# Attention values: high and low v side by side in one product of 65 columns, halves added on VectorE

## The diff under test

For seven of the eight (query tile, head) slots of a group, `v_hi` (33 columns with the ones) and `v_lo` (32 columns) lie side by side in one tile, and one matmul of 65 columns against `p_hi` replaces two of 33 and 32 columns. `p_lo` times `v_hi` is added to the first 33 columns as before. The high and the low half then stand apart in PSUM; a slot takes 66 columns of the bank. The eighth slot, for which the bank has no room at that width, keeps its three matmuls. `heads_out` gets a copy (32 columns of the eighth slot) and a sum over pairs (seven slots, 448 numbers in, 224 out) between the reciprocal and the multiplication, which now reads SBUF. The bank is declared free after the sum (`pv_free`), not after the multiplication (`o_r`).

```diff
+VBOTH = VW + DH
+SLOT_W = 2 * VW
+SLOTS = TT * HPG
...
-        v_hi = sb("v_hi", [P, TT, HEADS, VW], F16)
-        v_lo = sb("v_lo", [P, TT, HEADS, DH], F16)
+        v_both = sb("v_both", [P, TT, HEADS, VBOTH], F16)
+        v_hi, v_lo = v_both[:, :, :, 0:VW], v_both[:, :, :, VW:VBOTH]
...
-        rden = sb("rden", [P, TT, HPG])
+        rden = sb("rden", [P, SLOTS])
+        o_sum = sb("o_sum", [P, SLOTS * DH])
...
                     if j == 0 and (g > 0 or live(att - 1)):
-                        pe.wait_ge(o_r, nth(att, GROUPS, g) if g else nth(att - 1, GROUPS, GROUPS))
+                        pe.wait_ge(pv_free, nth(att, 2 * GROUPS, 2 * g) if g else nth(att - 1, 2 * GROUPS, 2 * GROUPS))
                     for t in range(TT):
-                        dst = PV[:, (t * HPG + j) * VW:(t * HPG + j + 1) * VW]
+                        slot = t * HPG + j
+                        both = slot < SLOTS - 1
+                        dst = PV[:, slot * SLOT_W:slot * SLOT_W + (VBOTH if both else VW)]
                         for k in range(TT):
                             ph = p_hi[:, h % (BEHIND + 1), k, t * P:(t + 1) * P]
-                            pe.matmul(dst, ph, v_hi[:, k, h, :], start=(k == 0), stop=False)
-                            pe.matmul(dst[:, 0:DH], ph, v_lo[:, k, h, :], start=False, stop=False)
-                            mm = pe.matmul(dst, p_lo[:, h % (BEHIND + 1), k, t * P:(t + 1) * P], v_hi[:, k, h, :],
+                            if both:
+                                pe.matmul(dst, ph, v_both[:, k, h, :], start=(k == 0), stop=False)
+                            else:
+                                pe.matmul(dst, ph, v_hi[:, k, h, :], start=(k == 0), stop=False)
+                                pe.matmul(dst[:, 0:DH], ph, v_lo[:, k, h, :], start=False, stop=False)
+                            mm = pe.matmul(dst[:, 0:VW], p_lo[:, h % (BEHIND + 1), k, t * P:(t + 1) * P], v_hi[:, k, h, :],
                                            start=False, stop=(k == TT - 1))
...
                 dve.wait_ge(pv_done, nth(att, HEADS, HPG * (g + 1)))
-                pv = PV[:, 0:TT * HPG * VW].rearrange("p (t j w) -> p t j w", t=TT, j=HPG)
+                last = (SLOTS - 1) * SLOT_W
+                pv = PV[:, 0:last].rearrange("p (s b w) -> p s w b", b=2, w=VW)
+                total = o_sum[:, :].rearrange("p (s d) -> p s d", d=DH)
...
-                dve.reciprocal(rden[:, :, :], pv[:, :, :, DH]).then_inc(rden_r, 1)
-                dve.wait_ge(rden_r, nth(att, GROUPS, g + 1))
-                dve.tensor_tensor(o_sb[:, g % 2, :, :].rearrange("p t (j d) -> p t j d", j=HPG), pv[:, :, :, 0:DH],
-                                  rden[:, :, :].unsqueeze(3).to_broadcast([P, TT, HPG, DH]), ALU.mult
+                dve.reciprocal(rden[:, :], PV[:, DH:last + VW:SLOT_W]).then_inc(rden_r, 1)
+                dve.tensor_copy(total[:, SLOTS - 1, :], PV[:, last:last + DH]).then_inc(pv_free, 1)
+                dve.tensor_reduce(total[:, 0:SLOTS - 1, :], pv[:, :, 0:DH, :], AX, ALU.add).then_inc(pv_free, 1)
+                dve.wait_ge(pv_free, nth(att, 2 * GROUPS, 2 * (g + 1)))
+                dve.tensor_tensor(o_sb[:, g % 2, :, :].rearrange("p t (j d) -> p (t j) d", j=HPG), total,
+                                  rden[:, :].unsqueeze(2).to_broadcast([P, SLOTS, DH]), ALU.mult
                                   ).then_inc(o_r, 1)
```

More of the change, by code:

```diff
@@ L348, in adaln_ffn_kernel @@
         rden_r = sem("rden_r")
+        pv_free = sem("pv_free")
         o_r = sem("o_r")
@@ L489, in _ @@
             pool.memset(sq[:, :, :, DH:DH + 1], EPS * QKV_SCALE ** 2).then_inc(c_pool, 1)
-            pool.memset(v_hi[:, :, :, DH:VW], 1.0).then_inc(c_pool, 1)
+            pool.memset(v_both[:, :, :, DH:VW], 1.0).then_inc(c_pool, 1)
             pool.wait_ge(c_pool, C_POOL)
@@ L652, in group_max @@
                         if live(att - 1):
-                            pe.wait_ge(o_r, nth(att - 1, GROUPS, GROUPS))
+                            pe.wait_ge(pv_free, nth(att - 1, 2 * GROUPS, 2 * GROUPS))
                         if ffn is not None and live(ffn - 1):
```

## The program it belongs to

```python
logits = jnp.einsum('bhqd,bhkd->bhqk', q, k) * d ** (-0.5)
attn = jax.nn.softmax(logits, axis=-1)
o = jnp.einsum('bhqk,bhkd->bhqd', attn, v)          # 16 heads, d = 32, 256 queries and keys
o = jnp.swapaxes(o, 1, 2).reshape(b, n, dim)
return o + o @ W_out
```

## The kernel as it stood

| what | value |
|---|---|
| median of three runs | 1189.18 us |
| the profiled execution's own time | 1188.35 us |
| its span in the trace | 1186.6 us |
| TensorE matmuls | busy 1082.6 us (91%), 9524 instructions |
| TensorE weight loads | busy 687.8 us (58%) |
| VectorE | busy 904.5 us (76%), 1609 instructions |
| ScalarE | busy 799.7 us (67%) |
| GpSimd | busy 573.7 us (48%) |
| chain that ended last | TensorE 73%, VectorE 12%, ScalarE 7%, issue 4% |
| mean granted TensorE clock | 0.968 of full speed |

### Its profile

How to read it: one execution, slowest core, us unless ns; L and a number is a source line. 1 busy time by engine, 2 the same in 40 slices (tenths; PEclk the granted TensorE clock), 3 DMA queues, 4 the chain that set the end, 5 groups by cost and what they waited for, 6 DMA issues and landing times.

```text
span 1186.6 us, 26312 instructions
## 1 busy us (share of the span) xinstructions
PE 1082.6 (91%) x9524; PEld 687.8 (58%) x9524; DVE 904.5 (76%) x1609; ACT 799.7 (67%) x1365; POOL 573.7 (48%) x370
## 2 busy tenths in 40 slices
PE   5635789999999999999999999999999999999797
PEld 4313456665656666665656566665656566666453
DVE  3594876878888887888788887878788888877544
ACT  2535476685868777685868687686858687675742
POOL 0534737181735537280826446380817355372525
PEclk9867889999999999999999999999999999999899
DMA  8251210312121121302121111213021211112001
GB/s 337 89 170 61 72 37 2 90 37 72 55 72 53 31 58 35 89 35 72 52 71 53 46 61 31 76 35 88 36 71 53 70 54 29 25 38 54 36 1 54
DMA packets 74445, 74.20 MB, mean 63 GB/s; under 512 B 6560, under 2 KB 55968, under 8 KB 73888
## 3 DMA queue, kind: packets, MB, share of 16 engines
q1 hardware_dynamic: 74400, 73.59, 20.6%
HBM read 39.89 MB, written 8.39 MB: 41 GB/s over the span
## 4 chain that ended last, share of the span: by engine, by line
PE 73%; DVE 12%; ACT 7%; issue 4%; POOL 2%; DMA 1%; DVEq 0%; SPq 0%; ACTq 0%; POOLq 0%
PE F L629 10%; PE F L631 9%; PE F L788 5%; PE F L789 5%; PE QA L599 3%; PE QA L600 3%; PE QA L601 3%; PE QB L599 3%; PE QB L600 3%; PE QB L601 3%; DVE rowmax L1077 3%; DVE xn_lo L1064 2%; PE T L817 2%; PE SA L685 2%; PE SB L685 2%
## 5 line engine op out<-in xcount | busy, mean ns | idle before, releaser
L788 PE MATMUL F<-yT_hi,fc_t 128*128 128x256 f16 x1024 | 227.7, 274 | 0.0
L789 PE MATMUL F<-yT_lo,fc_t 128*128 128x256 f16 x1024 | 227.3, 273 | 0.0
L557 POOL TENSOR_TENSOR rqk<-ssq,half 128x16 f32<-128x16 f32 x64 | 186.3, 2912 | 83.7 <-DVE ssq L1222 83.4
L629 PE MATMUL F<-proj_t,hs 128*128 128x512 f16 x512 | 196.8, 384 | 3.8 <-DVE hs L1186 3.8
L631 PE MATMUL F<-proj_t,hs 128*128 128x512 f16 x512 | 196.4, 384 | 0.0
L1186 DVE SCALAR_TENSOR_TENSOR hs<-hg,g_inv,hs 128x512 f16<-128x512 f32 x128 | 142.4, 1113 | 46.4 <-ACT hs L908 44.5
L528 POOL TENSOR_TENSOR acc<-acc,hg 128x512 f32<-128x512 f32 x96 | 148.1, 1543 | 8.6
L535 POOL TENSOR_TENSOR acc<-acc,hq 128x512 f32<-128x512 f32 x96 | 123.3, 1285 | 19.1 <-ACT hq L966 8.5
L1201 DVE TENSOR_TENSOR p_lo<-SA,p_hi 128x512 f16<-128x512 f32 x128 | 87.9, 687 | 50.0 <-ACT p_hi L932 50.0
L528 POOL TENSOR_TENSOR acc<-hg 128x512 f32<-128x512 f32 x16 | 20.3, 1267 | 212.5 <-DVE hs L1186 162.2
L522 POOL TENSOR_TENSOR rs<-var,half 128x1 f32<-128x1 f32 x32 | 17.7, 553 | 217.4 <-DVE var L1088 217.4
(11 more groups left out here) (188 smaller groups left out, 2775.5 us busy)
## 6 DMA issues: line engine op xcount, KB each, us to landing
stk<-qkT SPq DMA_DIRECT2D x128, 128.0 KB, 2.5
xtok<-in_x SPq DMA_DIRECT2D x16, 512.0 KB, 3.6
xT_sb<-in_xT SPq DMA_DIRECT2D x16, 512.0 KB, 3.3
stk<-qkT SPq DMA_DIRECT2D x128, 64.0 KB, 2.1
xres<-in_x SPq DMA_DIRECT2D x16, 512.0 KB, 3.4
out<-xres SPq DMA_DIRECT2D x16, 512.0 KB, 2.8
stk<-in_w_emb SPq DMA_DIRECT2D x1, 2048.0 KB, 7.9
proj_t<-in_w_fcT SPq DMA_DIRECT2D x2, 1024.0 KB, 12.5
```

The lines of the kernel that those rows point to most:

```text
L557: pool.tensor_tensor(rqk[:, n % 2, :], ssq[:, n % 2, :], half[:, :], ALU.pow).then_inc(rqk_r, 1)
L629: pe.matmul(FB[t][:, :], hs[:, 0, k // 2, col:col + P], proj_t[:, k, :], start=(k == 0), stop=False)
L788: pe.matmul(dst, w, yT_hi[:, k, :], start=(k == 0), stop=False)
L789: mm = pe.matmul(dst, w, yT_lo[:, k, :], start=False, stop=(k == KT - 1))
```

## Timing with the edit

The kernel now needs 2.5% more time.

The changed kernel takes 1218.69 us (median of four runs, 1215.85 to 1221.55) against 1189.03 us for the kernel before on the same chip: 1.0247 times as long, 95% interval 1.0233 to 1.0261. It is slower by 29.7 us; 1192 us was forecast, and the measured time lies above the range.

What follows compares the result with a forecast made beforehand. TensorE was taken to bound most of the head loop, but not its end. Per iteration 1.3 us saved, minus 0.65, 0.64 and some 0.2, loses 0.2 us, 3 us over sixteen iterations: 1192 us, between 1182 and 1200.

Steps and rivals of the forecast that it cites:

- products of 65 columns: Values products on TensorE: 896 replaced matmul pairs save 1.3 us an iteration, about 1.0 us ahead of the turn to VectorE.
- first division longer: First heads_out of an iteration: its added work falls into idle time of VectorE.
- second division longer: Second heads_out, in solid VectorE work ending in accf: about 0.65 us of TensorE's gain becomes a wait at the statistics matmuls.
- third division longer: Third heads_out, on VectorE: adds its 0.64 us in full to the chain.
- fourth division longer: Fourth heads_out: about uses up the room behind it; some 0.2 us an iteration counted for the tail.
- a 65-column matmul: Values product on TensorE: about 28 ns replaces two matmuls of 25 ns, saving some 23 ns, 896 times.
- a division would grow by 0.64 us: Each heads_out on VectorE: sum about 0.6 us, copy 0.1 us, four times an iteration, 41 us in all.
- a cheaper multiplication: Multiplication in heads_out: slightly cheaper, so that with sum and copy heads_out grows by 0.64 us.
- the way to a gain: VectorE follows TensorE's earlier starts, no statistics wait: 0.4 us an iteration gained, ending at 1183 us; faster given 0.32.

## Afterwards

### Why the prediction was wrong

The forecast was 1192 us, 3 us slower than before and within 1182 to 1200 us, with slower as the likeliest outcome; the kernel came out 29.7 us slower, so the way was right and the size ten times too small. The main cause of the loss is the copy and the sum that VectorE carries out between the last values product of a group and its division. In three of the four groups they lengthen the chain by their whole 0.58 us. With the first group's division as before, and the other three as changed, an iteration took 67.18 us, against 65.43 us with the same matmuls and all four divisions as before: 1.75 us, and 1210.6 against 1181.5 us in all, so 29 us. A wait for GpSimd in the first group adds 0.58 us an iteration, 8.7 us in all. The wider products give back only 0.52 us, 8 us in all. The iteration grew from 65.95 to 67.89 us. The terms below take the changes one after the other, each the difference of two profiled executions, the second to fourth divisions by where the delay shows up; so they add up by construction, and another order would split them differently:

| term, us an iteration | forecast | measured |
|---|---|---|
| products of 65 columns | -1.3 | -0.52 |
| first division longer, without the wait for GpSimd | 0 | 0.13 |
| wait of the first multiplication for GpSimd | not seen | 0.58 |
| second division longer | 0.65 | 0.61 |
| third division longer | 0.64 | about 0.58 |
| fourth division longer | 0.2 | about 0.56 |
| sum | 0.2 | 1.94 |

Point by point:

- That a 65-column matmul would cost about 28 ns where two of 25 ns stood was right: 29 ns was measured, and the eight starts of a product lie 0.20 us apart from first to last where twelve lay 0.28 us apart. Per matmul saved that is 20 ns and not 23 ns: by the starts alone 1.1 us an iteration, not 1.3 us.
- That a division would grow by 0.64 us was right in size: 0.58 us, from 0.67 to 1.25 us between the start of the reciprocal and the end of the multiplication. That a part of this would come back through a cheaper multiplication was wrong: it takes 0.42 us in both kernels.
- That TensorE's saving of 1.3 us an iteration would count but for one wait is the step that failed by most. With the wider products and the old divisions the iteration fell by 0.52 us. The products of heads 0 to 3 paid in full (0.28 us), those of heads 4 to 11 by 0.24 of 0.56 us, and those of heads 12 to 15 not at all. The chains of waits give the reason, which was not tried: around heads 6 to 8 the chain lies on ScalarE and VectorE for 3.6 us once TensorE comes earlier, and behind head 11 TensorE waits for them in any case. The forecast knew that the chain leaves TensorE behind head 11, and still counted the last four products.
- That the first division falls into idle time, for which the forecast gave no row, failed almost as far: 0.71 us an iteration where nothing was counted. It was nearly right for the work itself (0.13 us). What was missed is that the multiplication now reads two operands from SBUF while GpSimd adds up squares. It took 0.99 us in place of 0.42 us, and with one operand in PSUM the kernel was 8.7 us faster. The idle time behind it is about 0.46 us long: of the 0.59 us of work alone 0.13 us is left at the end of the iteration, of the 1.16 us of work and wait 0.71 us. So the wait costs its full length because the work has already used up that room; the wait without the added work was not tried.
- That the second division would turn about 0.65 us of the gain into a wait was right in size (0.61 us) and wrong in place, so the size is partly luck. The wait was forecast at the statistics matmuls, which need the sum `accf` of VectorE; `accf` was over at 684.13 us, and they started at 684.55 us without waiting for it. In the chain the delay reaches TensorE through the PSUM bank in which it transposes (`T`), as VectorE empties that bank later.
- That the third division counts in full was right (about 0.58 us).
- That the fourth would about use up the room behind it, and cost 0.2 us, was wrong: the delay reaches the next iteration almost whole (about 0.56 us). TensorE's last matmul ahead of the transposition of the last group (the turn) starts at 694.44 us and the turn at 694.97 us, where the starts had been 0.21 us apart; and the matmuls behind the turn start 0.60 us after it, where it had been 0.29 us.

The forecast named the way to a gain as VectorE following TensorE's earlier starts, with no wait at the statistics matmuls. That wait did stay away, and there was still no gain: with VectorE's work unchanged the earlier starts brought 0.5 us an iteration. On top of the longer divisions the products were worth less still: with the old matmuls and the new divisions an iteration took 68.12 us, in the whole change 67.89 us. These 0.23 us are 0.3 us less than 0.52 us, and the first multiplication, which waits for GpSimd, is 0.27 us longer with the wider products (0.99 us for 0.72 us).

These terms belong to single profiled executions; that of the changed kernel is the slowest of its four runs (1221.55 us). The two kernels whose first multiplication reads two SBUF operands while GpSimd adds vary most from run to run, by 5.7 and 5.3 us, against 1.1 us with the wider products and the old divisions and 1.9 us with the operand in PSUM; that the wait's length is what varies was not tried.

### What to carry to other kernels

Work moved from a busy engine to a less busy one is free only where the second engine is off the chain at that moment; a share of 76% over the whole span says nothing on that. Here 40 us more on VectorE, put between a product and the low part of the next head, cost more than the matmuls saved could return. Before an operand moves from PSUM to SBUF, look at what GpSimd runs at that time; and count a saving on the leading engine only in the stretches in which the chain really lies on it.

### What the runs showed of the hardware

A VectorE multiplication of 256 columns with one operand in PSUM took 0.42 us in all 64 places, in the kernel before and in the changed kernel with one operand put back into PSUM, there also with 0.70 us of a GpSimd addition still to run. With both operands in SBUF it took 0.42 to 0.44 us in the steady iterations where no GpSimd instruction ran long into it (0.16 us at most), and 0.98 to 1.09 us in the first group of most iterations. In a steady iteration it started at 670.15 us inside this GpSimd `tensor_tensor`, which ended at 670.86 us, and ended itself 0.28 us after that:

```profile
669.59 1.27 POOL L540 TENSOR_TENSOR acc<-acc,hq 128x512 f32<-128x512 f32 x1
```

Where only 0.40 us of the GpSimd instruction were left, it took 0.68 us, and where 0.44 us were left (with the old matmuls), 0.72 us, again 0.28 us beyond. So it looks like a wait for the end of the GpSimd instruction and not like a slower rate. The Trainium skill, page "SBUF — State Buffer", section "Who interferes with whom", states that a VectorE instruction with two SBUF inputs and a GpSimd instruction that reads SBUF contend, and that the one that starts second is blocked until the first is over; in the steady iterations the trace agrees (0.99 us against 0.42 us).

In the first iteration, where GpSimd runs `tensor_scalar` instructions of 5.4 us, the wait ended earlier than the recorded end: the multiplication took 2.86 us with 4.31 us of such an instruction left, 1.10 us with 2.55 us left, 1.45 us before its end both times, and 0.42 us with 1.11 us left. So there the wait was not for the whole instruction as the profile records it; its GpSimd spans are rough.
